# Gated MLP: a shared matmul for the last inner channels, zero-padded contractions, and the next tokens loaded through GpSimd's queue

## The diff under test

Up tiles 0 to 20 keep their 16 matmuls. The last 64 channels of each half (2666 to 2729) now lie side by side in `W1S`, so up tile 21 is 8 matmuls that give both halves in one output of 128 partitions. Tile 20 writes 106 useful rows, and the spare rows of `W2S` and `ACTB` are set to zero, so every down matmul contracts over 128 partitions. `down` waits for the last tile of `ACTB` only before its 22nd matmul. The w1 load becomes 13 transfers, and `XC` is loaded by GpSimd's queue: the first block's ahead of w1, the others where GpSimd comes to that block's statistics.

```diff
     def rows(j):
-        return 128 if j < 21 else 42
+        return 128 if j < 20 else 106 if j == 20 else 64
...
         def up(C, j):
...
             for mc in range(8):
-                wa = mc * 5460 + 128 * j
                 r = H2B[:, mc * 512:mc * 512 + 512]
-                pe.matmul(PS[0:M, c0:c0 + 512], W1S[:, wa:wa + M], r,
+                if j == 21:
+                    wa = mc * 5460 + 5332
+                    m = pe.matmul(PS[:, c0:c0 + 512], W1S[:, wa:wa + 128], r,
+                                  start=(mc == 0), stop=(mc == 7))
+                    continue
+                wg = mc * 5460 + 128 * j
+                pe.matmul(PS[:, c0:c0 + 512], W1S[:, wg + 2666:wg + 2794], r,
                           start=(mc == 0), stop=(mc == 7))
-                m = pe.matmul(PS[0:M, 1024 + c0:1536 + c0], W1S[:, wa + 2730:wa + 2730 + M], r,
+                m = pe.matmul(PS[:, 1024 + c0:1536 + c0], W1S[:, wg:wg + 128], r,
                               start=(mc == 0), stop=(mc == 7))
...
         def down(C, ct):
             if ct == 0:
-                pe.wait_ge(act_ok, 22 * (C + 1))
+                pe.wait_ge(act_ok, 22 * C + 21)
...
             for jn in range(22):
-                M = rows(jn)
+                if ct == 0 and jn == 21:
+                    pe.wait_ge(act_ok, 22 * C + 22)
                 m = pe.matmul(PS[:, c0:c0 + 512],
-                              W2S[0:M, ...], ACTB[0:M, ...], ...)
+                              W2S[:, ...], ACTB[:, ...], ...)
...
     def f2_dve(v, l, x_in, x_out):
+        v.memset(W2S[:, 20 * 1024:22 * 1024], 0.0).then_inc(w2_pad, 1)
+        v.memset(ACTB[:, 20 * 512:22 * 512], 0.0).then_inc(act_pad, 1)
+        v.wait_ge(act_pad, l + 1)
...
     def f2_act(a, l, x_in, x_out):
+                p0, c0 = (0, 1024) if j < 21 else (64, 0)
                 a.activation(GTMP[j % 2][0:M, :],
-                             PS[0:M, 1024 + 512 * (j % 2):1536 + 512 * (j % 2)], AF.Gelu,
+                             PS[p0:p0 + M, c0 + 512 * (j % 2):c0 + 512 * (j % 2) + 512], AF.Gelu,
...
     def f2_pool(g, l, x_in, x_out):
+        def load_xc(C):
+            if c == 0:
+                g.wait_ge(xc0, l + 1)
+            else:
+                g.wait_ge(h2, C)
+            g.dma_start(xc[:, 0:4, :], ...).then_inc(xc_in, 16)
+            g.dma_start(xc[:, 4:8, o:512], ...).then_inc(xc_in, 16)
+
+        load_xc(8 * l)
         for i in range(6):
-            for o in (0, 2730):
-                c0, c1 = o + 512 * i, o + min(512 * i + 512, 2730)
-                g.dma_start(w1s[:, :, c0:c1], w1d[:, :, c0:c1]).then_inc(w1_in[i], 16)
+            a0, a1, g1 = 512 * i, min(512 * i + 512, 2730), min(512 * i + 512, 2666)
+            g.dma_start(w1s[:, :, 2666 + a0:2666 + a1], w1d[:, :, a0:a1]).then_inc(w1_in[i], 16)
+            g.dma_start(w1s[:, :, a0:g1], w1d[:, :, 2730 + a0:2730 + g1]).then_inc(w1_in[i], 16)
+        g.dma_start(w1s[:, :, 5396:5460], w1d[:, :, 5396:5460]).then_inc(w1_in[5], 16)
         for jn in range(22):
...
             for kind, q, i in stat_order(C):
+                if kind == "ln" and q > C and i == 0:
+                    load_xc(q)
                 stat_tile(kind, q, i)

     def f2_sp(s, l, x_in, x_out):
-        def load_xc(C):
-            ...
-        load_xc(8 * l)
         for C in range(8 * l, 8 * l + 8):
             c = C % 8
-            if c < 7:
-                load_xc(C + 1)
```

More of the change, by code:

```diff
@@ L1066, in build_nc @@
     w1_in = [sem(f"w1_in{i}") for i in range(6)]; w2_in = sem("w2_in")
+    w2_pad = sem("w2_pad"); act_pad = sem("act_pad")
     xc0 = sem("xc_column0"); xc_in = sem("xc_in"); rb1 = sem("stat_cast"); rb2 = sem("stat_tile"); st_mm = sem("stat_mm")
@@ L1112, in up @@
         def up(C, j):
-            M = rows(j)
             if j == 0:
@@ L1116, in up @@
             if C % 8 == 0 and j % 4 == 0:
-                pe.wait_ge(w1_in[j // 4], 32 * (l + 1))
+                pe.wait_ge(w1_in[j // 4], (32 if j < 20 else 48) * (l + 1))
             if C > 0 or j >= 2:
@@ L1139, in down @@
             for jn in range(22):
-                M = rows(jn)
+                if ct == 0 and jn == 21:
+                    pe.wait_ge(act_ok, 22 * C + 22)
                 m = pe.matmul(PS[:, c0:c0 + 512],
-                              W2S[0:M, jn * 1024 + ct * 128:jn * 1024 + ct * 128 + 128],
-                              ACTB[0:M, jn * 512:jn * 512 + 512], start=(jn == 0),
+                              W2S[:, jn * 1024 + ct * 128:jn * 1024 + ct * 128 + 128],
+                              ACTB[:, jn * 512:jn * 512 + 512], start=(jn == 0),
                               stop=(jn == 21))
@@ L1270, in f2_act @@
                     a.wait_ge(act_ok, 22 * C + j - 1)
+                p0, c0 = (0, 1024) if j < 21 else (64, 0)
                 a.activation(GTMP[j % 2][0:M, :],
-                             PS[0:M, 1024 + 512 * (j % 2):1536 + 512 * (j % 2)], AF.Gelu,
-                             bias=SM[l]["b1g"][0:M, j:j + 1]).then_inc(gelu, 1)
+                             PS[p0:p0 + M, c0 + 512 * (j % 2):c0 + 512 * (j % 2) + 512], AF.Gelu,
+                             bias=SM[l]["b1g"][p0:p0 + M, j:j + 1]).then_inc(gelu, 1)
             if l == 1 and c > 0:
@@ L1281, in f2_pool @@
     def f2_pool(g, l, x_in, x_out):
+        def load_xc(C):
+            c = C % 8
+            xc = XC[:].rearrange("p (m t) -> p m t", t=512)
+            o = 1 if c == 0 else 0
+            if c == 0:
+                g.wait_ge(xc0, l + 1)
+            else:
+                g.wait_ge(h2, C)
+            g.dma_start(xc[:, 0:4, :], col3(x_in, 512 * c, 512 * c + 512)[:, 0:4, :]).then_inc(
+                xc_in, 16)
+            g.dma_start(xc[:, 4:8, o:512],
+                        col3(x_in, 512 * c - 1 + o, 512 * c + 511)[:, 4:8, :]).then_inc(xc_in, 16)
+        load_xc(8 * l)
         w1s = W1S[:].rearrange("p (m c) -> p m c", c=5460)
@@ L1284, in f2_pool @@
         for i in range(6):
-            for o in (0, 2730):
-                c0, c1 = o + 512 * i, o + min(512 * i + 512, 2730)
-                g.dma_start(w1s[:, :, c0:c1], w1d[:, :, c0:c1]).then_inc(w1_in[i], 16)
+            a0, a1, g1 = 512 * i, min(512 * i + 512, 2730), min(512 * i + 512, 2666)
+            g.dma_start(w1s[:, :, 2666 + a0:2666 + a1], w1d[:, :, a0:a1]).then_inc(w1_in[i], 16)
+            g.dma_start(w1s[:, :, a0:g1], w1d[:, :, 2730 + a0:2730 + g1]).then_inc(w1_in[i], 16)
+        g.dma_start(w1s[:, :, 5396:5460], w1d[:, :, 5396:5460]).then_inc(w1_in[5], 16)
         for jn in range(22):
-            r0, r1 = 128 * jn, min(2730, 128 * jn + 128)
-            g.dma_start(W2S[0:r1 - r0, jn * 1024:jn * 1024 + 1024],
-                        ffn_h[l]["w2"][r0:r1, :]).then_inc(w2_in, 16)
+            r0 = 128 * jn if jn < 21 else 2666
+            if jn == 20:
+                g.wait_ge(w2_pad, l + 1)
+            g.dma_start(W2S[0:rows(jn), jn * 1024:jn * 1024 + 1024],
+                        ffn_h[l]["w2"][r0:r0 + rows(jn), :]).then_inc(w2_in, 16)
         def stat_tile(kind, q, i):
@@ L1497, in _b1cols @@
     w = np.zeros(22 * 128, np.float32)
-    w[:2730] = v
+    w[:2666] = v[:2666]
+    w[2688:2752] = v[2666:]
+    w[2752:] = v[2666:]
     return np.ascontiguousarray(w.reshape(22, 128).T)
```

## The program it belongs to

```python
# per sequence: attention layer with layernorm, then two of these layers, then a last layernorm
x = _layernorm(x + attention(x))
x0 = x
for l in range(2):
    x = x + local_attention(shift_token(x)) @ wo[l]
    h = shift_token(x)                       # second half of the channels: token t-1
    h = (h - mu) / sqrt(var + 1e-05) * lg + lb
    h = h @ w1 + b1                          # 1024 -> 5460
    a, g = split(h, 2)                       # 2730 each
    h = a * gelu(g, exact)
    x = x + h @ w2 + b2                      # 2730 -> 1024
out = _layernorm(x0 + x)
```

## Baseline

| | before |
|---|---|
| median of 3 runs | 5616.38 us (5614.31 to 5617.81) |
| profiled execution | 5622.69 us, its span 5621.1 us |
| cores, spans | 5607.3 to 5621.1 us |
| PE busy | 4972.5 us, 88% |
| DVE / ACT / POOL busy | 2161.0 / 2823.5 / 1086.1 us |
| F2 of the first layer | from 2766 us, first up matmul at 2832.6 us |
| F2 of the second layer | from 4462 us, first up matmul at 4527.9 us |
| queue q0 (issued by GpSimd) | 63936 packets, 75.56 MB, 9.3% of 16 engines |
| queue q1 (issued by SyncE) | 137760 packets, 261.35 MB, 13.9% of 16 engines |

### One profiled run, no edit

The page is one execution under the profiler, slowest core; times in us unless marked ns, Lnnn a source line. Parts: engine busy times, 40 slices in busy tenths (PEclk is TensorE's granted clock), DMA queues, the critical chain, the costliest instruction groups (busy, mean ns, idle before and its releaser), DMA issues.

```text
span 5621.1 us, 104985 instructions; the slowest of 8 cores (5607.3 to 5621.1 us)
## 1 busy us (share of the span) xinstructions
PE 4972.5 (88%) x40288; PEld 2441.3 (43%) x40288; DVE 2161.0 (38%) x3216; ACT 2823.5 (50%) x3385; POOL 1086.1 (19%) x1244
## 2 busy tenths in 40 slices
PE   6999999999999984888589999995898579999995
PEld 3555555555555542444234444442444234444442
DVE  1122222122222224777432323324777433444443
ACT  3999999999999962555211111112555211111110
POOL 0000000000000004566411011004565412222211
PEclk9999999999999996999799999997999889999997
DMA  6000010100000004222572111114122472333323
GB/s 106 2 9 32 9 39 17 24 32 9 32 2 32 17 29 92 51 72 76 125 124 70 46 45 45 49 48 94 48 76 74 118 134 77 104 110 98 101 79 96
DMA packets 202181, 343.62 MB, mean 61 GB/s; under 512 B 19852, under 2 KB 65932, under 8 KB 200672
## 3 DMA queue, kind: packets, MB, share of 16 engines
q1 hardware_dynamic: 137760, 261.35, 13.9%
q0 software_dynamic: 63936, 75.56, 9.3%
HBM read 311.74 MB, written 100.66 MB: 73 GB/s over the span
## 4 chain that ended last, share of the span: by engine, by line
PE 55%; ACT 22%; DVE 7%; issue 6%; DMA 5%; POOL 3%; ACTq 1%; DVEq 0%; SPq 0%; POOLq 0%
ACT P L464 21%; PE PS L1141 11%; PE PS L1124 10%; PE PS L1126 10%; PE PS L604 5%; PE PS L254 4%; PE PS L277 3%; PE PS L292 2%; PE PS L695 2%; PE PS L629 2%; DMA out<-Y 1%; DVE DIAG L806 1%; PE PS L656 1%; DMA Y<-xE 1%; PE PS L715 1%
## 5 line engine op out<-in xcount | busy, mean ns | idle before, releaser
L464 ACT ACTIVATE P<-PS 128x1024 bf16<-128x1024 f32 x2048 | 1905.6, 1075 | 59.2 <-PE PS L277 54.4
L1124 PE MATMUL PS<-H2B,W1S 128*128 128x512 bf16 (+1 forms) x2816 | 1075.0, 382 | 57.9 <-DVE H2B L1191 37.6
L1126 PE MATMUL PS<-H2B,W1S 128*128 128x512 bf16 (+1 forms) x2816 | 1074.5, 382 | 0.0
L292 PEld LDWEIGHTS PS<-VVT,P 128*128 128x128 bf16 x16384 | 771.4, 98 | 276.4 <-issue 32.2
L292 PE MATMUL PS<-VVT,P 128*128 128x65 bf16 x16384 | 828.0, 194 | 23.4 <-DVE ATOK L406 22.9
L277 PE MATMUL PS<-QV,KV 64*128 64x512 bf16 x4096 | 805.2, 385 | 21.6 <-ACT P L464 17.5
L1271 ACT ACTIVATE GTMP<-PS,B1G 128x512 f32<-128x512 f32 x352 | 241.9, 687 | 994.9 <-PE PS L1126 994.7
L1141 PE MATMUL PS<-ACTB,W2S 128*128 128x512 bf16 (+1 forms) x2816 | 637.8, 380 | 31.1 <-DVE ACTB L1203 31.1
L1203 DVE SCALAR_TENSOR_TENSOR ACTB<-PS,B1A,GTMP 128x512 bf16<-128x512 f32 x352 | 264.0, 750 | 860.9 <-ACT GTMP L1271 860.5
L935 ACT ACTIVATE PX<-PS 128x1024 bf16<-128x1024 f32 (+3 forms) x312 | 309.5, 992 | 353.9 <-PE PS L695 336.0
L604 PE MATMUL PS<-WQKV,HT 128*128 128x512 bf16 x1536 | 375.8, 392 | 116.6 <-POOL HT L1023 108.3
(11 more groups left out here) (132 smaller groups left out, 5234.9 us busy)
## 6 DMA issues: line engine op xcount, KB each, us to landing
W1S<-w POOLq DMA_DIRECT2D x20, 1024.0 KB, 46.8
RT<-xT SPq DMA_DIRECT2D x8, 2048.0 KB, 10.0
xA<-RT SPq DMA_DIRECT2D x64, 256.0 KB, 2.2
XRW<-xA SPq DMA_DIRECT2D x8, 2048.0 KB, 8.5
xB<-XRW SPq DMA_DIRECT2D x64, 256.0 KB, 2.4
R<-xB SPq DMA_DIRECT2D x64, 256.0 KB, 2.8
xC<-R SPq DMA_DIRECT2D x64, 256.0 KB, 2.0
XRW<-xC SPq DMA_DIRECT2D x8, 2048.0 KB, 8.5
```

The lines of the kernel that those rows point to most:

```text
L292: m = pe.matmul(PS[:, ab + qs * 65:ab + qs * 65 + 65], P4[kc % 4][:, g * 512 + qs * 128:g * 512 + qs * 128 + 128], VVT[p % 2][:, g * 2080 ...
L464: a.activation(P4[B % 4][:], PS[:, c0:c0 + 1024], AF.Exp, scale=1.0 / 1024.0).then_inc(p_exp, 1)
L1124: pe.matmul(PS[0:M, c0:c0 + 512], W1S[:, wa:wa + M], r, start=(mc == 0), stop=(mc == 7))
L1126: m = pe.matmul(PS[0:M, 1024 + c0:1536 + c0], W1S[:, wa + 2730:wa + 2730 + M], r, start=(mc == 0), stop=(mc == 7))
```

## Expected

TensorE was taken to bound the gated MLP, running matmul on matmul. 5616 - 55 - 14 + 68 = 5615, stated as 5613 us, no change; 8 times in 10 between 5585 and 5640.

## On the chip

New time over old: 0.9941, so faster.

The changed kernel took 5585.78 us (median of 4 runs, 5581.46 to 5589.91) against 5617.1 us: ratio 0.9941, 95% interval 0.9927 to 0.9955, so 31 us faster. The profiled execution has a span of 5588.3 us; the cores lie between 5562.1 and 5588.3 us.

What follows compares the result with a forecast made beforehand.

Steps and rivals of the forecast that it cites:

- Y transfers: Layer two, up tiles: waits of 20.3 us behind Y, queued behind XC on SyncE's queue; moving XC gives back 14 us.
- costs of 68 us: GpSimd's longer issue list 5 us, TensorE's stops for the second block's XC 31 and 29 us, slow matmuls 3 us.
- Fewer matmuls and the later wait: Gated MLP blocks: 8 matmuls fewer save 1.7 us, the earlier tile awaited before down about 1.7 us; 55 us over 16 blocks.
- The late XC of the second block: Queued behind w1 and w2 on GpSimd's queue, it stops TensorE after 11 up tiles: 31 us, about 29 in layer two.
- Longer issue list on GpSimd: Stage start: three more issues at about 0.8 us delay GpSimd's statistics by 2.4 us per layer, 5 us.

## Looking back

### Why the prediction was wrong

Forecast: 5613 us, no change. Measured: 5585.78 us, 31 us faster, at the very edge of the range given (5585 to 5640); that it would be faster by over 0.2% had a chance of 0.35. The main cause is that the change makes every block of the gated MLP 5.2 us shorter (121.3 to 116.1 us), 83 us over 16 blocks, and costs only about 50 us at the starts of the two stages. The forecast had gains of 55 us from the blocks and 14 us from the Y transfers against costs of 68 us. By the distances of matmul starts the 5.2 us are 1.73 us of matmuls left out, 1.71 us of wait before the down phase, 1.67 us of pauses at partition switches in the down matmuls, and 0.11 us of a pause before the last up tile.

- **Fewer matmuls and the later wait, 16 x 3.4 = 55 us.** This was right. The wait before the down phase fell from 31.1 to 4.6 us over the kernel. With the wait put back to all 22 tiles it was 32.3 us and the kernel 38 us slower (28 us of wait, the rest from down phases that ran partly at a lower clock). With tile 21 blown up to 16 matmuls again, the gated MLP stages took 21 us more.
- **The step that failed: the gains held no term for the zero-padded contractions.** Filling the last matmul of every down tile from 42 to 128 partitions was put at nothing, without a reason. But the down phase of 176 matmuls took 39.72 us before and 38.15 us after; with only the 22nd matmul of each tile back on fewer partitions (64), it took 39.72 us again. Starts of down matmuls lie 0.216 us apart, but 0.312 us before the short one and 0.319 us behind it: 0.10 us at each switch, 1.67 us a block with the switch back to the up matmuls, 27 us in all, which is as much as the forecast lay too high. The sign was there to be read in the trace before: 39.72 / 176 = 0.2257 us a matmul in the down phase where the up matmuls stood 0.2163 us apart. A smaller pause of the same kind went with it: the first matmul of the last up tile, which wrote 42 output channels instead of 128, started 0.11 us late, 2 us in all; no run changed this alone. The Trainium skill, "TensorEngine Tiling (Array Packing)", section "Key Properties", says that changing the tiling mode drains TensorE. Pauses of 0.10 us at each switch would fit that, but no run here shows that a matmul over 42 or 64 partitions is another tiling mode.
- **The late XC of the second block.** XC, the tokens of the next block, was expected behind all weights on GpSimd's queue, with TensorE standing for its statistics. The mechanism was right, the size too large: stops of 19.3 and 15.1 us instead of 31 and 29. The transfer landed 131 us after the stage's start where 138 was forecast, and TensorE came to the spot 5 us later than forecast, counted from the stage's start, since the first up matmul came later. With all XC back on SyncE's queue both stops vanished and the kernel took 0.9872 instead of 0.9941 of the time before, 39 us. The Trainium skill, "DMA: Bandwidth & Descriptors", section "Two DMAs through the same engine are not ordered", says that within one queue of one DMA engine descriptors start in order but are pipelined. The trace agrees: the two halves of XC landed at 2885.1 and 2893.2 us and the last w2 load at 2887.9, so XC ended behind the weights, 55.6 us after its issue, but not strictly in order of issue; on SyncE's queue it landed at most 21.8 us after its issue in the kernel before.
- **Longer issue list on GpSimd, 5 us.** Too small: the first up matmul came 74.1 us after the stage's start where it had come after 66.5, some 14 us for both layers (mean of eight cores). Two issues of XC and one more of w1 are 2.5 us; the other 5 us are a gap in which GpSimd stood before its 20th w2 load. With XC on SyncE and the w1 load in 12 transfers again the gap disappeared.
- **Y transfers, 14 us back.** In layer two the last layernorm of an earlier block (Y) is carried through the up tiles, and its transfers were taken to queue behind XC on SyncE's queue. The six waits of 20.3 us that this was built on lie in five blocks, not six. Nothing came back: these waits were 22.4 us before and 22.1 us after, means of eight cores. The next Y load was issued 8.7 us after the store before it (4787.13 to 4795.86), and still 7.7 us after it with XC on another queue (4786.94 to 4794.64). XC's transfers were still under way at that time (GpSimd issued them at 4784.7), so another queue did not move them out of the way; that sharing the DMA engines with them is what held Y up is likely but was not shown.

So costs were over by some 16 us, Y by 14 us the other way, and that these two nearly cancelled is luck; what decided the outcome is the missing padding term. With all XC on SyncE and 12 w1 loads the two stages took 83 us less than before, which is the gain of the matmul changes alone.

### What to carry to other kernels

Cost a matmul stream by the distance of starts in the very loop that changes, and compare loops: one that is some per cent slower per matmul than its neighbour is paying for something, here for the switch to fewer contraction partitions and back once per output tile, and padding with zeros takes it away. Before a load is moved to another queue, ask what is already queued there: behind 11.2 MB of w1 and 5.6 MB of w2 (counted in bf16, as they are held on the chip) a 2 MB load landed when they were done, and an in-order TensorE queue turned that into a full stop although the data was for the next block.

### What the runs showed of the hardware

- A switch between matmuls that contract over 128 partitions and ones over 42 or 64 cost 0.10 us each way: 39.72 against 38.15 us for 8 tiles of 22 matmuls with one short matmul in each. The first matmul after a switch from 128 to 42 output channels started 0.11 us late.
- With 13 w1 transfers queued, GpSimd stood before its 20th w2 load, for 5.1 us on average in the changed kernel and between nothing and 13.7 us by core, layer and kernel; with 12 it never did, and the wait for the zeroing was in the list both times.
- A 2 MB load on the queue of the weights landed 55.6 us after its issue, and at most 21.8 us after it on the other queue.
- After a wait of 2.0 us before a down phase TensorE's granted clock was 0.69 in the next 4 us in some blocks, and 1.00 in others after the same wait; a low one cost 1.68 us. After the 19.3 us stop the next 12 matmuls stood 0.43 us apart at a granted clock of 0.50, the lower of the two levels (1.2 GHz), and then 0.22 us.
